# The last tile of a fused attention and expert block: filler products on TensorE, an earlier finish of tile T-2, and a different engine for one group of copies

## Chip, cores and metric

The kernel runs on one core of a Trainium2 chip. The metric is the device time of one execution in microseconds (us); the median of three runs is given, and beside it one profiled execution, from which all rows come.

## What is computed

The input x has 2 x 2048 rows of 1024 numbers. The reference, cut to what matters:

```python
h = layernorm(x)
q, k, v = (h @ w.T + b for w, b in ((wq, bq), (wk, bk), (wv, bv)))   # each (rows, 32 heads, 32)
scores = einsum('bshd,bstd->bsht', q, k) / sqrt(32)                  # heads against heads, per row
x = x + einsum('bsht,bstd->bshd', softmax(scores), v)
h = layernorm(x)
weights, selected = top_k(h @ gate_w.T, 2)                           # 2 of 8 experts
w_full = the softmax of the two weights, set at the selected experts
out = x + h @ base_w.T + base_b + 2.0 * lora(h, lora_A, lora_B, w_full)   # rank 16 for each expert
```

Attention goes over the 32 heads of one row, so rows do not depend on each other.

## The kernel before, in words

The 4096 rows are T = 32 tiles of 128. Every number that enters a wide product is split into two fp16 parts, a high and a low one, and a product is the sum of high x high, low x high and high x low (the weights' low parts of k, q and v are left out by a branch when they are all zero).

Each engine has its own instruction stream, written out by hand: `pipeline` (L371) calls `step` for tiles 0 and 1, loops over tiles 2 to T-2, calls `step` once more for the last tile with `nxt=False`, and then `tail`. The streams are held together by semaphores alone; an engine works strictly in its own order. In step t an engine works on the attention of tile t and on the second half (norm, gate, experts, base layer) of tile t-1. So when the steps are over, the tail has still to do the context and the whole second half of tile T-1, and the end of tile T-2.

The parts of the last step and the tail that the change and the prediction name:

- `spread_v` (L353) copies v's two parts onto a block diagonal, one group c of four copies (each 32 partitions x 512 fp16) at a time, all recorded at L357. In every step ScalarE makes groups 0 and 1, then, behind the high part of the probabilities (L755), group 2 (`C_ACT_LAST`); VectorE makes group 3 (`C_DVE`) behind the transpose of the probabilities, and then the probabilities' low part (L1201).
- `context` (L1387) on TensorE waits for all sixteen copies and for that low part, and multiplies: 96 small products, L1301.
- `gate_rest` (L990) on VectorE turns the gate's two best values into the rows `low` of tile T-2, its last instruction at L1011. `turn_low` (L1339, product at L1342) transposes them on TensorE, ScalarE copies them back (`low_copy`, L671), and `dense_lora` (L1354, products at L1359) adds them to the base layer's accumulators `dense_acc`.
- `attention_end` (L1027) on VectorE takes the context out of PSUM (transpose at L1031), adds the residual and takes the statistics of the second norm; `norm2` (L1044) writes the normed rows at L891. GpSimd's `base_bias` (L536, instruction at L539) waits for them too.
- `turn2` (L1321) transposes the normed rows on TensorE (L1309), ScalarE writes their high part (`x2_high`, L627, L633), VectorE their low part (`x2_low`, L968, L971).
- `finish` (L1017) on VectorE takes one half of a tile's output out of `dense_acc` (L1024) and frees that accumulator (`base_free`); SP stores the tile when both halves are done.
- The tail on TensorE then runs 32 wide products of the high part (`dense_terms`, L1369, recorded at L1374), waiting ahead of each half for `base_free` from tile T-2's `finish`; then `experts` (L1334 to L1336), 16 products of the low part (L1374), `turn_low` and `dense_lora` of tile T-1.

PSUM holds three accumulators `acc[0]` to `acc[2]` for the projections of k, q and v; VectorE's `add_bias` (L935) empties them. The second half of q is the last to use `acc[0]` in a step. `x_hi` and `w_hi[FIRST]` are the tile's high part and the high part of k's weights.

Of the kernel before, what the change touches and what calls it, by code (L numbers as in the profile page):

```python
# [34 lines left out]
KC = HID // P  # L35
HALF = 512
# [28 lines left out]
def block_kernel(nc, x, wT, agT, lora_b, biases, out):  # L65
    T = x.shape[0] // P
    with ExitStack() as ctx:
# [127 lines left out]
        x_hi = sb("x_hi", [P, KC, P], F16)  # L195
# [157 lines left out]
        def spread_v(copy, c):  # L353

            for j in range(NQ):
                src = v_parts_t[j * QD:(j + 1) * QD, c::NQ, :, :].rearrange("p t a c -> p a t c")
                copy(diag[c * QD:(c + 1) * QD, :, c, j::NQ, :], src).then_inc(vdiag_ready, 1)  # L357
# [207 lines left out]
        def _(act):  # L565
# [148 lines left out]
            def step(t, prev, nxt):  # L714
                if not prev:
                    return first_step()
                if nxt:
                    row_statistics(t + 1)
                    normalise_quads(t + 1)

                act.wait_ge(at_ready, t + 1)
                if prev:

                    act.wait_ge(vdiag_ready, 4 * NQ * t)
                nc.scalar.copy(k_parts[:, 0, :, :], turned3).then_inc(a_hi_ready, 1)
                x2_high(t - 1)

                act.wait_ge(bt_ready, t + 1)
                if prev:

                    act.wait_ge(ctx_acc, t)
                nc.scalar.copy(dense_parts[:, :, 0, :], turned3).then_inc(b_hi_ready, 1)  # L732

                act.wait_ge(vt_ready, t + 1)

                act.wait_ge(adiag_ready, 2 * 16 * NQ * (t + 1))
                nc.scalar.copy(v_parts_t[:, :, 0, :], turned3).then_inc(v_hi_ready, 1)  # L737
                if prev:
                    gate_exp(t - 1)

                act.wait_ge(shifted, t + 1)
                nc.scalar.activation(soft, soft, ACT.Exp, scale=score_undo[:, 0:1]).then_inc(exped, 1)

                act.wait_ge(v_lo_ready, t + 1)
                act.wait_ge(scored, t + 1)
                for c in C_ACT_FIRST[:1]:
                    spread_v(nc.scalar.copy, c)
                if nxt:
                    x1_high(t + 1)
                    low_copy(t - 1)  # L750
                for c in C_ACT_FIRST[1:]:
                    spread_v(nc.scalar.copy, c)

                act.wait_ge(pt_ready, t + 1)
                nc.scalar.copy(dense_parts[:, :, 0, :], turned3).then_inc(p_hi_ready, 1)  # L755
                for c in C_ACT_LAST:
                    spread_v(nc.scalar.copy, c)
                if prev and not nxt:
                    low_copy(t - 1)

# [8 lines left out]
        def _(dve):  # L769
# [198 lines left out]
            def x2_low(p):  # L968

                dve.wait_ge(x2hi_ready, p + 1)  # L970
                nc.vector.tensor_tensor(x2_lo, rows_ps, x2_hi, ALU.subtract).then_inc(x2lo_ready, 1)  # L971
# [45 lines left out]
            def finish(p, n, x1):  # L1017
                s = slice(n * HALF, (n + 1) * HALF)
                if n == 0:

                    dve.wait_ge(x1_biased, p + 1)
                    dve.wait_ge(y_stored, 16 * (p + 1))
                dve.wait_ge(base_acc, 2 * p + n + 1)
                nc.vector.scalar_tensor_tensor(out=y[:, s], in0=dense_acc[n][:, :], scalar=w_undo[:, BASE_:BASE_ + 1],  # L1024
                                               in1=x1[:, s], op0=ALU.mult, op1=ALU.add).then_inc(base_free, 1)
# [112 lines left out]
            def step(t, prev, nxt):  # L1138
                if not prev:
                    return first_step()  # L1140
                if prev:

                    dve.wait_ge(vt_ready, t)
                    add_bias(t, 0, FIRST, 0, a_acc, a_biased)
                    attention_end(t - 1, x1)
                    add_bias(t, 1, FIRST, 1, a_acc, a_biased)
                    norm2(t - 1, x1)
                    turn_first(t)

                    dve.wait_ge(at_ready, t + 1)  # L1150
                    add_bias(t, 0, SECOND, 2, b_acc, b_biased)
                    first_low(t)
                add_bias(t, 1, SECOND, 0, b_acc, b_biased)
                x2_low(t - 1)

                dve.wait_ge(b_biased, 2 * t + 2)
                dve.wait_ge(a_lo_ready, t + 1)
                nc.vector.transpose(turned.rearrange("p (t h) -> p h t", t=QD), ev_heads).then_inc(bt_ready, 1)  # L1158

                dve.wait_ge(bt_ready, t + 1)  # L1160
                add_bias(t, 0, "v", 1, v_acc, v_biased)
                if nxt:
                    turn_quads(t + 1)
                add_bias(t, 1, "v", 2, v_acc, v_biased)

                dve.wait_ge(v_biased, 2 * t + 2)
                dve.wait_ge(b_lo_ready, t + 1)
                nc.vector.transpose(turned.rearrange("p (t d) -> p d t", t=QD),  # L1168
                                    ev.rearrange("p (h d) -> p d h", h=HEADS)).then_inc(vt_ready, 1)
                if prev:  # L1170
                    gate_top(t - 1)

                dve.wait_ge(scored, t + 1)
                scores = attn_ps[:, :].rearrange("p (t c) -> p t c", t=QD)
                s3 = soft.rearrange("p (t c) -> p t c", t=QD)
                nc.vector.tensor_reduce(top[:, :], scores, AX.X, ALU.max).then_inc(top_ready, 1)
                dve.wait_ge(top_ready, t + 1)
                nc.vector.tensor_tensor(s3, scores, top[:, :].unsqueeze(2).to_broadcast([P, QD, QD]),
                                        ALU.subtract).then_inc(shifted, 1)
                if nxt:  # L1180
                    gate_rest(t - 1)

                dve.wait_ge(exped, t + 1)
                nc.vector.tensor_reduce(den[:, :], s3, AX.X, ALU.add).then_inc(den_ready, 1)
                dve.wait_ge(den_ready, t + 1)
                nc.vector.reciprocal(inv[:, :], den[:, :]).then_inc(inv_ready, 1)
                dve.wait_ge(inv_ready, t + 1)
                nc.vector.scalar_tensor_tensor(out=s3, in0=s3, scalar=2.0 ** A_SCALE_EXP,
                                               in1=inv[:, :].unsqueeze(2).to_broadcast([P, QD, QD]), op0=ALU.mult,
                                               op1=ALU.mult).then_inc(prob_ready, 1)  # L1190

                dve.wait_ge(prob_ready, t + 1)
                dve.wait_ge(v_lo_ready, t + 1)
                nc.vector.transpose(turned, soft).then_inc(pt_ready, 1)
                if nxt:
                    x1_low(t + 1)
                for c in C_DVE:
                    spread_v(nc.vector.tensor_copy, c)

                dve.wait_ge(p_hi_ready, t + 1)  # L1200
                nc.vector.tensor_tensor(dense_parts[:, :, 1, :], turned3, dense_parts[:, :, 0, :],  # L1201
                                        ALU.subtract).then_inc(p_lo_ready, 1)
                if not nxt:
                    gate_rest(t - 1)
                else:
                    finish(t - 1, 0, x1)
                    finish(t - 1, 1, x1)

            def tail(t):

                dve.wait_ge(pt_ready, t)
                attention_end(t - 1, x1_last)
                norm2(t - 1, x1_last)
                x2_low(t - 1)
                finish(t - 2, 0, x1)
                finish(t - 2, 1, x1)
                gate_top(t - 1)
                gate_rest(t - 1)
                finish(t - 1, 0, x1_last)
                finish(t - 1, 1, x1_last)  # L1220
# [5 lines left out]
        def _(pe):  # L1226
# [202 lines left out]
            def step(t, prev, nxt):  # L1429
# [40 lines left out]
                else:  # L1470
                    dense_halves(t - 1)

            def tail(t):
                context(t - 1)
                turn_low(t - 2)
                dense_lora(t - 2)
                turn2(t - 1)

                pe.wait_ge(x2hi_ready, t)
                for n in range(NB):  # L1480

                    pe.wait_ge(base_free, 2 * t - 1 + n)
                    dense_terms(n, 0, 2, True)
                experts(t - 1)
                for n in range(NB):
                    dense_terms(n, 2, 3, False)
                turn_low(t - 1)
                dense_lora(t - 1)
# [33 lines left out]
```

## Time and profile before

| | |
|---|---|
| median of three runs | 1341.43 us (1341.17 to 1341.87) |
| profiled execution, own time | 1342.09 us |
| its span in the trace | 1339.8 us |
| TensorE busy | 1276.6 us, 95% of the span |
| VectorE, ScalarE, GpSimd busy | 1113.1, 694.4, 274.0 us |
| mean granted TensorE clock | 0.983 of full speed |

The span is the time from the first to the last recorded instruction; the execution's own time is 2.29 us longer than its span. TensorE products are pipelined and their ends are modelled, so the distance from one start to the next is the better price of a product in a stream. The granted clock stands as a share of the full 2.4 GHz: 1.00 is that level, 0.50 is 1.2 GHz, and a value between them is a stretch in which it changed. In rows of the timeline the square bracket at the end says how long the engine had been idle and what ended that.

### The profile page before, as it was taken

Reading aid. Unit: us, or ns where it says so; the run is one execution under the profiler, and the core shown is the slowest. Engines: PE = TensorE matmul, PEld = TensorE weight load, DVE = VectorE, ACT = ScalarE, POOL = GpSimd, SP = SyncE. Lnnn points to the kernel's source line nnn. Section 1 sums busy time; section 2 is a strip of 40 time slices with the busy share of each in tenths; the row PEclk is TensorE's granted clock in tenths of the full one; section 3 lists DMA queues with packets and bytes.
Section 4 is the critical chain, followed back from the end, with each engine's and each line's share of the span. In section 5 each row is a group of like instructions: output and inputs, shape, how many; then the busy total and the mean of one; then the engine's idle time right before and its main releaser. Section 6 shows DMA issues by size and latency. Waiting matters only on the chain.

```text
span 1339.8 us, 29902 instructions
## 1 busy us (share of the span) xinstructions
PE 1276.6 (95%) x12260; PEld 669.7 (50%) x12260; DVE 1113.1 (83%) x1590; ACT 694.4 (52%) x1080; POOL 274.0 (20%) x301
## 2 busy tenths in 40 slices
PE   4766999999999999999999999999999999999996
PEld 1433555555555555555555555545555555455543
DVE  5877888888888888888888888888888888888873
ACT  6775545444555454445555544455455444554540
POOL 0021212222112122222121222222222221121120
PEclk9988999999999999999999999999999999999998
DMA  9532221233322212322222222322212233222110
GB/s 363 220 95 46 84 75 50 63 78 78 78 59 66 66 60 63 78 78 67 66 70 58 60 71 78 78 63 67 74 52 57 78 79 78 63 64 73 36 33 32
DMA packets 162008, 103.68 MB, mean 77 GB/s; under 512 B 135616, under 2 KB 136640, under 8 KB 161984
## 3 DMA queue, kind: packets, MB, share of 16 engines
q1 hardware_dynamic: 161984, 103.36, 28.0%
q8 instruction: 15, 0.25, 0.1%
q14 instruction: 9, 0.07, 0.0%
HBM read 69.78 MB, written 16.78 MB: 65 GB/s over the span
## 4 chain that ended last, share of the span: by engine, by line
PE 90%; DVE 4%; ACT 3%; issue 2%; DMA 0%; SPq 0%; POOL 0%; DVEq 0%; ACTq 0%; POOLq 0%
PE acc L1235 24%; PE acc L1244 24%; PE dense_acc L1351 23%; PE attn_ps L1301 7%; PE dense_acc L1359 4%; PE attn_ps L1309 2%; PE low_ps L1334 1%; PE low_ps L1336 1%; PE low_ps L1335 1%; ACT work L357 1%; PE dense_acc L1374 1%; ACT base_parts L575 1%; DVE v_parts L842 1%; DVE base_parts L842 1%; ACT w_hi_q L599 0%
## 5 line engine op out<-in xcount | busy, mean ns | idle before, releaser
L1351 PE MATMUL dense_acc<-base_parts,x 128*128 128x512 f16 x1488 | 329.8, 379 | 0.0
L357 ACT COPY work<-work 32x512 f16<-32x512 f16 x384 | 236.0, 614 | 8.6
L1351 PEld LDWEIGHTS dense_acc<-base_parts,x 128*128 128x128 f16 x1488 | 143.1, 98 | 167.0
L935 DVE SCALAR_TENSOR_TENSOR work<-acc,acc_to_a,biases_sb 128x512 f32<-128x512 f32 x192 | 143.6, 749 | 51.0 <-PE acc L1244 45.7
L1235 PE MATMUL acc<-w_hi_k,x_hi 128*128 128x512 f16 x496 | 119.2, 384 | 6.0 <-DVE x_lo L966 6.0
L1235 PE MATMUL acc<-w_hi_q,x_hi 128*128 128x512 f16 x496 | 118.8, 383 | 0.0
L1244 PE MATMUL acc<-w_hi_q,x_lo 128*128 128x512 f16 x496 | 118.3, 382 | 0.0
L1244 PE MATMUL acc<-w_hi_k,x_lo 128*128 128x512 f16 x496 | 117.7, 380 | 0.0
L1244 PE MATMUL acc<-v_parts,x_lo 128*128 128x512 f16 x496 | 117.2, 379 | 0.0
L1235 PE MATMUL acc<-v_parts,x_hi 128*128 128x512 f16 x496 | 117.2, 379 | 0.0
L527 POOL TENSOR_TENSOR work<-work 128x1024 f16<-128x1024 f32 x31 | 66.0, 2130 | 231.0 <-ACT work L732 231.0
L737 ACT CAST work<-work 128x1024 f16<-128x1024 f32 x31 | 32.4, 1045 | 148.2 <-DVE work L1168 148.2
L656 ACT COPY quad_stats<-low_ps 128x8 f32<-128x8 f32 x31 | 5.2, 166 | 195.7 <-PE low_ps L1318 195.7
L1301 PE MATMUL attn_ps<-work 128*32 128x128 f16 x6144 | 100.0, 222 | 5.6 <-ACT work L357 5.1
L1301 PEld LDWEIGHTS attn_ps<-work 128*32 128x32 f16 x6144 | 88.6, 98 | 22.9 <-issue 12.7
L505 POOL TENSOR_TENSOR columns<-columns 128x1 f32<-128x1 f32 x31 | 5.9, 191 | 459.6 <-ACT x_turned L650 452.8
L533 POOL TENSOR_TENSOR work<-work 128x1024 f16<-128x1024 f32 x32 | 68.1, 2128 | 116.7 <-ACT work L737 114.6
L732 ACT CAST work<-work 128x1024 f16<-128x1024 f32 x31 | 32.4, 1045 | 98.4 <-DVE work L1158 98.4
L539 POOL TENSOR_TENSOR work<-work,biases_sb 128x1024 f32<-128x1024 f32 x32 | 75.9, 2371 | 32.0 <-DVE work L891 32.0
L1031 DVE STREAM_TRANSPOSE work<-attn_ps 128x1024 f32<-128x1024 f32 x32 | 62.5, 1952 | 23.8 <-PE attn_ps L1301 23.8
L1235 PEld LDWEIGHTS acc<-w_hi_k,x_hi 128*128 128x128 f16 x496 | 46.3, 98 | 71.2 <-issue 24.9
L1244 PEld LDWEIGHTS acc<-w_hi_q,x_lo 128*128 128x128 f16 x496 | 48.9, 99 | 59.7 <-issue 2.1
(194 smaller groups left out, 2136.2 us busy)
## 6 DMA issues: line engine op xcount, KB each, us to landing
work<-x_dram SPq DMA_DIRECT2D x64, 512.0 KB, 3.7
work<-work SPq DMA_DIRECT2D x256, 64.0 KB, 2.0
work<-x_dram SPq DMA_DIRECT2D x124, 128.0 KB, 3.7
out_dram<-work SPq DMA_DIRECT2D x31, 512.0 KB, 2.9
work<-wT_dram SPq DMA_DIRECT2D x17, 512.0 KB, 5.8
v_parts<-wT_dram SPq DMA_DIRECT2D x8, 512.0 KB, 13.7
base_parts<-wT_dram SPq DMA_DIRECT2D x5, 512.0 KB, 11.3
biases_sb<-bias_dram SPq DMA_DIRECT2D x4, 512.0 KB, 8.0
```

The costliest lines, as they stand in the source:

```text
L357: copy(diag[c * QD:(c + 1) * QD, :, c, j::NQ, :], src).then_inc(vdiag_ready, 1)
L527: nc.gpsimd.tensor_tensor(dense_parts[:, :, 1, :], turned3, dense_parts[:, :, 0, :], ALU.subtract).then_inc(b_lo_ready, 1)
L533: nc.gpsimd.tensor_tensor(v_parts_t[:, :, 1, :], turned3, v_parts_t[:, :, 0, :], ALU.subtract).then_inc(v_lo_ready, 1)
L539: nc.gpsimd.tensor_tensor(x1, x1, bias["base"][:, :], ALU.add).then_inc(x1_biased, 1)
L732: nc.scalar.copy(dense_parts[:, :, 0, :], turned3).then_inc(b_hi_ready, 1)
L935: nc.vector.scalar_tensor_tensor(out=ev[:, s], in0=acc[bank][:, :], scalar=acc_to_a[:, i:i + 1], in1=bias[g][:, s], op0=ALU.mult, op1=ALU. ...
L1031: nc.vector.transpose(turned.rearrange("p (h d) -> p d h", h=HEADS), attn_ps[:, :].rearrange("p (t d) -> p d t", t=QD)).then_inc(ctx_turne ...
L1235: nc.tensor.matmul(dst, x_hi[:, k, :], w_hi[g][:, k, cols], start=(k == 0), stop=False)
L1244: mm = nc.tensor.matmul(dst, x_lo[:, k, :], w_hi[g][:, k, cols], start=False, stop=(k == KC - 1))
L1301: mm = nc.tensor.matmul(attn_ps[c * QD:(c + 1) * QD, i4 * P:(i4 + 1) * P], dense_parts[:, i, dense_part, :], diag[:, spread_part, :, i, :] ...
L1351: nc.tensor.matmul(dense_acc[n][:, :], rows_part[:, k, :], w_part[:, k, cols], start=(k == 0 and m == 0), stop=False)
L1359: nc.tensor.matmul(dense_acc[n][:, :], low[:, :], lora_up[:, n * HALF:(n + 1) * HALF], start=False, stop=True).then_inc(base_acc, 1)
```

## The change

Three edits, all of them in the last step and the tail.

1. In the last step group 2 of v's copies moves from ScalarE to VectorE, which makes it ahead of group 3.
2. VectorE's tail makes both halves of `finish(t - 2)` ahead of `x2_low(t - 1)` and no longer behind it.
3. TensorE's tail gets `keep_busy(n)`: n products of the shape of the wide ones, on the tile's old `x_hi` and k's weights, into `acc[0]`, each starting that accumulator anew; nothing reads them. There are 8 ahead of `context`, 16 between `dense_lora` and `turn2`, and 4 behind `turn2`, and ahead of the first a wait for the last `add_bias` from `acc[0]`.

```diff
                 act.wait_ge(pt_ready, t + 1)
                 nc.scalar.copy(dense_parts[:, :, 0, :], turned3).then_inc(p_hi_ready, 1)
-                for c in C_ACT_LAST:
-                    spread_v(nc.scalar.copy, c)
+                if nxt:
+                    for c in C_ACT_LAST:
+                        spread_v(nc.scalar.copy, c)
                 if prev and not nxt:
                     low_copy(t - 1)
...
-                for c in C_DVE:
+                for c in C_DVE if nxt else C_ACT_LAST + C_DVE:
                     spread_v(nc.vector.tensor_copy, c)
...
                 norm2(t - 1, x1_last)
-                x2_low(t - 1)
                 finish(t - 2, 0, x1)
                 finish(t - 2, 1, x1)
+                x2_low(t - 1)
                 gate_top(t - 1)
...
+            def keep_busy(n):
+
+                for i in range(n):
+                    nc.tensor.matmul(acc[0][:, :], x_hi[:, i % KC, :], w_hi[FIRST][:, i % KC, 0:HALF], start=True,
+                                     stop=True)
+
             def tail(t):
+
+                pe.wait_ge(b_biased, 2 * t)
+                keep_busy(KC)
                 context(t - 1)
                 turn_low(t - 2)
                 dense_lora(t - 2)
+                keep_busy(2 * KC)
                 turn2(t - 1)
+                keep_busy(KC // 2)
 
                 pe.wait_ge(x2hi_ready, t)
```

KC is 8 and HALF is 512, so a filler product has a stationary operand of 128 x 128 and a moving one of 128 x 512, in fp16.

## Rows read from the trace of the kernel before

**Rows 1.** The page: TensorE's busy time; its granted clock in 40 slices.
```profile
PE 1276.6 (95%) x12260; PEld 669.7 (50%) x12260; DVE 1113.1 (83%) x1590; ACT 694.4 (52%) x1080; POOL 274.0 (20%) x301
...
PEclk9988999999999999999999999999999999999998
```

**Rows 2.** The chain that ended last, merged: start, us, engine, tile, line, count.
```profile
1305.01 2.78 PE attn_ps L1301 x49
1307.87 1.95 DVE work L1031
1319.27 9.97 PE dense_acc L1374 x32
```

**Rows 3.** Windows of 0.4 us, TensorE: length, busy time (count), granted clock, DMA share, GB/s.
```profile
1304.60:1305.00 0.40, 0.00 (x0) 0.62 0.00 0
...
1307.80:1308.20 0.40, 0.37 (x1) 0.61 0.00 0
...
1314.60:1315.00 0.40, 0.40 (x4) 0.92 0.00 0
...
1325.00:1325.40 0.40, 0.40 (x2) 0.78 0.00 0
```

**Rows 4.** Timeline, last step's end: start, us, engine, line, operation, count, idle before.
```profile
1291.94 10.53 PE L1351 MATMUL dense_acc<-base_parts,x 128*128 128x512 f16 x48
...
1300.55 1.25 DVE L357 COPY work<-work 32x512 f16<-32x512 f16 x4
1301.36 1.04 ACT L755 CAST work<-work 128x1024 f16<-128x1024 f32 x1
1302.43 2.53 ACT L357 COPY work<-work 32x512 f16<-32x512 f16 x4
1302.43 1.23 DVE L1201 TENSOR_TENSOR work<-work 128x1024 f16<-128x1024 f32 x1 [0.63 <-ACT work L755]
...
1305.01 2.75 PE L1301 MATMUL attn_ps<-work 128*32 128x128 f16 x96 [2.54 <-ACT work L357]
1305.14 0.35 DVE L1011 SCALAR_TENSOR_TENSOR low<-low_ps,columns,best_no 128x128 f32<-128x128 f32 x1
```

**Rows 5.** Timeline of the tail, to the wide products.
```profile
1308.52 1.98 PE L1359 MATMUL dense_acc<-lora_up,low 128*128 128x512 f32 x4 [0.36 <-ACT low L674]
...
1313.66 0.81 DVE L891 TENSOR_SCALAR work<-work,mv,columns 128x1024 f32<-128x1024 f32 x1 [0.74 <-POOL columns L522]
...
1314.53 1.63 PE L1309 MATMUL attn_ps<-ident,work 128*128 128x128 f32 x8 [4.02 <-DVE work L891]
...
1316.20 1.01 ACT L633 CAST x<-attn_ps 128x1024 f16<-128x1024 f32 x1 [7.73 <-PE attn_ps L1309]
...
1318.38 1.40 DVE L1024 SCALAR_TENSOR_TENSOR work<-dense_acc,w_undo_bits,work 128x512 f32<-128x512 f32 x2
```

**Rows 6.** Timeline of the step before, where the granted clock is full throughout.
```profile
1269.36 1.52 PE L1301 MATMUL attn_ps<-work 128*32 128x128 f16 x96
...
1270.94 1.96 DVE L1031 STREAM_TRANSPOSE work<-attn_ps 128x1024 f32<-128x1024 f32 x1 [0.65 <-PE attn_ps L1301]
...
1281.19 1.04 PE L1309 MATMUL attn_ps<-ident,work 128*128 128x128 f32 x8
...
1281.69 0.75 DVE L935 SCALAR_TENSOR_TENSOR work<-acc,acc_to_a,biases_sb 128x512 f32<-128x512 f32 x1
```

**Rows 7.** Timeline of the tail, from the experts on.
```profile
1329.08 0.22 PE L1334 MATMUL low_ps<-ag_hi,x 128*128 128x136 f16 x1
...
1330.50 3.62 PE L1374 MATMUL dense_acc<-base_parts,x 128*128 128x512 f16 x16
...
1332.91 0.35 DVE L1011 SCALAR_TENSOR_TENSOR low<-low_ps,columns,best_no 128x128 f32<-128x128 f32 x1
...
1333.95 0.27 PE L1342 MATMUL low_ps<-ident,low 128*128 128x128 f32 x1
```

## The prediction

> **What bounds the kernel now.** I read the page first [rows 1]: TensorE is busy for 95% of the span and its granted clock is full in nearly every slice; the last slice alone among the late ones is short of it. The steps in the loop are therefore bound by TensorE, and the change touches none of them. Next comes the chain that ended last [rows 2]. Its last 35 us no longer run along TensorE alone: context products, then VectorE's transpose of them, then 32 wide products that take 9.97 us. So the tail is a relay from TensorE to VectorE and back, and each leg of it counts in full. The windows [rows 3] show where TensorE's clock went: full up to 1304.6, half from there to about 1308.0, half again from about 1314.9 to 1325.2. Both falls come after the engine has stood idle: the last step's products end at 1291.94 + 10.53 = 1302.47 [rows 4], and the products of L1359 end at 1310.5 with 4.02 us of waiting behind them [rows 5]. The timeline then gives each leg [rows 4, 5, 7], and the step before gives the same legs at the full clock [rows 6].
>
> **Copies of group 2.** In the old order the context waits 2.54 us for ScalarE, whose four copies end at 1302.43 + 2.53 = 1304.96; it starts at 1305.01 [rows 4]. On VectorE four such copies take 1.25 us, so eight end at 1300.55 + 2.50 = 1303.05. The high part of the probabilities is there at 1301.36 + 1.04 = 1302.40, so VectorE no longer waits for it, and its low part (1.23 us) runs from 1303.05 to 1304.28. The context can start at about 1304.33, 0.68 us earlier. If these copies cost on VectorE what they cost on ScalarE (0.63 us each), the low part would end at 1305.56, 0.6 us later than ScalarE's last copy does now, and VectorE's next work would come 1.9 us later than now; I take the VectorE row, the same function and shape, and keep the other end. Behind the copies on VectorE stands the rest of the gate for tile T-2: it ends now at 1305.14 + 0.35 = 1305.49 and shifts with the low part by 0.62 us, to 1306.11.
>
> **The first eight products.** The wait ahead of them asks for the last bias add from that accumulator, which ended at about 1281.69 + 0.75 = 1282.44 [rows 6], so it costs nothing. A wide product in a stream at the full clock costs 3.45 / 16 = 0.216 us (from 1330.50 to the next product at 1333.95 [rows 7]). Eight take 1.73 us, from about 1302.4 to 1304.1: covered by the wait for 1304.33, with 0.2 us to spare. If they keep the clock full, the context takes what it takes in the step before: VectorE's transpose starts 1270.94 - 1269.36 = 1.58 us after it [rows 6], not 1307.87 - 1305.01 = 2.86 us. The context would be out at 1305.91, and VectorE is free only at 1306.11, so what is late next is the gate on VectorE. L1031 starts at about 1306.11 in place of 1307.87 [rows 2]: **1.76 us** earlier. The normed rows follow through unchanged instructions and end at 1313.66 + 0.81 - 1.76 = 1312.71, and the transposes on TensorE start at about 1312.77, not 1314.53 [rows 5].
>
> **The sixteen products.** The rows `low` are ready at 1306.11, the context is by then over, and after the transpose (0.27 [rows 7]) and ScalarE's copy, with the handovers an estimate of 0.9 us together, L1359 starts at about 1307.0 and takes 1.98 us [rows 5]. Sixteen products then run to at most 1309.0 + 3.45 = 1312.45. The normed rows come at 1312.71, so they are covered with some 0.3 us to spare; what they overrun would delay the transposes by as much.
>
> **The transposes and the last four.** Eight transposes take 1.04 us at the full clock [rows 6] and 1.63 us in the tail now, where the clock falls under them [rows 3, 5]. Of the difference of 0.59 I take 0.5, as the first stationary load has no earlier product to hide under here. ScalarE's high part thus starts at about 1316.20 - 1.76 - 0.5 = 1313.94 and ends 1.01 later, at 1314.95 [rows 5]. Four products (0.86 us) lie inside that.
>
> **The moved finish.** It is two VectorE instructions, 1.40 us for both [rows 5], now right behind the normed rows: 1312.71 to 1314.1. They need L1359's products, done by 1309.0, the biased x1 of that tile and an earlier store, both a step old. SP's store of tile T-2, 512 KB, hangs on them and leaves some 4 us earlier; nothing shares its queue there. Behind them `x2_low` starts when ScalarE is done at 1314.95, so it is not late, and its reader, the experts, comes 7 us later. GpSimd's bias for the last tile starts with them and is read only at the end. In the old order the wide products wait for the first half of this finish (1318.38 + 0.7), though their rows were ready at 1316.20 + 1.01 = 1317.21 [rows 5]; in the new one they wait for the rows alone. They start at 1314.95 + 0.1 = 1315.05 in place of 1319.27 [rows 2]: **4.2 us** earlier, of which 1.76 from the context, 0.5 from the transposes and 1.9 from the order.
>
> **The wide products.** They take 1329.08 - 1319.27 = 9.81 us now [rows 2, 7], as the clock is low for the first 5.9 us of them [rows 3]. At the full clock 32 take 6.90. **2.9 us** more. From the experts on nothing is changed, and VectorE's gate there still ends (1332.91 + 0.35) before TensorE asks for it (1333.95) [rows 7].
>
> **The sum.** 4.2 + 2.9 = 7.1 us. The profiled execution of 1342.09 (span 1339.8) becomes 1335.0, and the median, 0.66 below it, 1341.43 - 7.1 = **1334.3 us**.
>
> **Weighing a rule against it.** All of it hangs on the clock, which here was lost twice after idle time [rows 3]. In the new tail the weakest place is from 1312.45 to 1315.05: some 0.3 us of waiting, 1.1 us of transposes, four products, 0.2 us of waiting. The rows show transposes at the full clock between wide products [rows 6], and transposes under which the clock was lost [rows 3, 5], but in that case 4.02 us of idle time stood ahead of them. The Trainium skill, "TensorE: Matmul & The Clock Gate", Part 4 on PE-mode transpose, says that transposes do not count as busy time for the clock as products do. By that rule these 1.1 us are as good as idle, and the sum would be the one of the first rival; no run here shows it yet.
>
> **Rivals.**
> - *The clock falls once more around the transposes*, because they and the waits beside them leave too little work there. For it speaks [rows 3], where it fell under the transposes; against it, that ahead of them stand sixteen products and no idle time. If the low stretch then covers as much of the wide products as now, they cost 9.81 us again: a gain of 4.2, **1337.2 us**. A low stretch like the first one, 3.2 us, takes 1.6 of the gain: 1335.9.
> - *The products don't do what they are for*: the clock falls at every place as now, and only the order helps. The context starts 0.68 us earlier but is slow, so the relay gains 0.68; the wide products gain another 1.9 from the order and none from the clock. A gain of 2.6, **1338.8 us**. Against it: products of this very shape run at the full clock throughout the step [rows 6, 7].
> - *The filler itself becomes the wait*, and the kernel is slower. TensorE takes its work in order, so the sixteen products stand ahead of the transposes. At half the clock L1359 takes 1.7 us more and they take 6.90: they end at 1309.0 + 1.7 + 6.90 = 1317.6, and the transposes start 3 us later than now. If the clock is low to the end of the wide products too, these take 13.8 us in place of 9.81; with the 1.9 from the order given back, that is 3.1 + 4.0 - 1.9 = 5.2 us slower, **1346.6 us**. It decides only if the clock is already low when the sixteen begin: at the full clock they end ahead of the normed rows. Against it: the longest wait between TensorE's work up to there is half a microsecond.
>
> **How the numbers follow.** A difference of 0.2%, 2.7 us, is about what a measurement can tell from none. My forecast gets 0.80, the first rival 0.12, the second 0.04, the third 0.04. Unknown terms inside the forecast: the handovers (0.3 either way), the transposes (0.5 less or 0.1 more), copies at ScalarE's price (which puts L1031 at 1307.39 and takes 1.3 of the gain), and the spread of the runs, 0.4. Together 1333.3 to 1336.0. Taking in the first rival leaves out under 0.1 in all: **1333.3 to 1337.3**. Faster by over 0.2%: the forecast and the first rival and a little of the second, 0.93; within: 0.03; slower: 0.04.
>
> **What would show it.** The context starts near 1304.3 at a granted clock of 1.00, ahead of it no ScalarE copy but eight of VectorE; L1031 is held up by VectorE's own gate and not by TensorE; the transposes start within 0.1 us of the normed rows; the wide products are released by ScalarE's L633 at about 1315.0, and 32 of them last 6.9 us; the end lies 10.7 us behind the first expert product, as now. I am wrong if any window from 1302 to 1322 shows a clock below 1.00, if the transposes wait for the sixteen, or if the copies on VectorE take more than 0.35 us each.

## The result, and the profile after

The changed kernel takes 1335.28 us in the median of six runs (1334.31 to 1336.34), the kernel before, with as many, 1341.47 us (1341.17 to 1342.56). The ratio is 0.9953, with a 95% interval of 0.9940 to 0.9966: faster by 6.2 us, 0.47%. The profiled execution took 1334.80 us, with a span of 1332.5 us, 7.3 us less than the span before.

The timeline of the changed kernel, from the last step's base products to the low part's products (lines behind the first edit are one higher than before; the fillers are recorded at L1477):

```profile
1291.86 10.53 PE L1352 MATMUL dense_acc<-base_parts,x 128*128 128x512 f16 x48
...
1300.47 2.51 DVE L357 COPY work<-work 32x512 f16<-32x512 f16 x8
...
1302.23 1.89 PE L1477 MATMUL acc<-w_hi_k,x_hi 128*128 128x512 f16 x8
1303.00 1.23 DVE L1202 TENSOR_TENSOR work<-work 128x1024 f16<-128x1024 f32 x1
...
1304.38 1.52 PE L1302 MATMUL attn_ps<-work 128*32 128x128 f16 x96 [0.26 <-DVE work L1202]
...
1305.72 0.35 DVE L1012 SCALAR_TENSOR_TENSOR low<-low_ps,columns,best_no 128x128 f32<-128x128 f32 x1
1306.01 1.95 DVE L1032 STREAM_TRANSPOSE work<-attn_ps 128x1024 f32<-128x1024 f32 x1
...
1306.81 1.98 PE L1360 MATMUL dense_acc<-lora_up,low 128*128 128x512 f32 x4 [0.35 <-ACT low L674]
...
1308.63 3.62 PE L1477 MATMUL acc<-w_hi_k,x_hi 128*128 128x512 f16 x16
...
1311.81 0.81 DVE L892 TENSOR_SCALAR work<-work,mv,columns 128x1024 f32<-128x1024 f32 x1 [0.74 <-POOL columns L522]
1312.54 1.40 DVE L1025 SCALAR_TENSOR_TENSOR work<-dense_acc,w_undo_bits,work 128x512 f32<-128x512 f32 x2
1312.67 1.09 PE L1310 MATMUL attn_ps<-ident,work 128*128 128x128 f32 x8 [0.43 <-DVE work L892]
...
1313.60 1.03 PE L1477 MATMUL acc<-w_hi_k,x_hi 128*128 128x512 f16 x4
1313.80 1.01 ACT L633 CAST x<-attn_ps 128x1024 f16<-128x1024 f32 x1 [7.05 <-PE attn_ps L1310]
...
1314.87 7.08 PE L1375 MATMUL dense_acc<-base_parts,x 128*128 128x512 f16 x32 [0.24 <-ACT x L633]
```

The reader is to see three things. The context waits 0.26 us for VectorE's low part where it waited 2.54 us for ScalarE [rows 4]. VectorE's L1032 has no idle time ahead of it: it follows the gate's L1012, so the gate and no longer TensorE is what came last. And the wide products are released by ScalarE's high part (`<-ACT x L633`) after 0.24 us, where the wait was for VectorE's finish [rows 5].

TensorE's windows of the changed kernel (length, busy time and count, granted clock, DMA share, GB/s):

```profile
1304.00:1308.00 4.00, 3.17 (x101) 1.00 0.02 4
1308.00:1312.00 4.00, 4.00 (x18) 1.00 0.00 0
1312.00:1316.00 4.00, 3.33 (x20) 1.00 0.31 120
1316.00:1320.00 4.00, 4.00 (x20) 1.00 0.04 15
```

The clock is full throughout; the two falls of [rows 3] are gone. The chain that ended last shows the same in its merged form, with the context gone from it and the wide products 2.9 us shorter than in [rows 2]:

```profile
1306.01 1.96 DVE work L1032
1314.87 7.08 PE dense_acc L1375 x32
```

### The profile page after: what moved, and what is told of

It reads as the page before. It is cut to its first block, busy times and chain, and to the rows that moved or that the text cites. A ratio compares the mean times of both kernels' runs of the same rounds, so it can differ in the third digit from the quotient of the medians.

```text
span 1332.5 us, 29958 instructions
## 1 busy us (share of the span) xinstructions
PE 1276.2 (96%) x12288; PEld 669.0 (50%) x12288; DVE 1114.2 (84%) x1594; ACT 692.1 (52%) x1076; POOL 273.5 (21%) x301
## 4 chain that ended last, share of the span: by engine, by line
PE 90%; DVE 4%; ACT 3%; issue 2%; DMA 0%; SPq 0%; POOL 0%; DVEq 0%; ACTq 0%; POOLq 0%
PE acc L1236 24%; PE acc L1245 24%; PE dense_acc L1352 24%; PE attn_ps L1302 7%; PE dense_acc L1360 4%; PE attn_ps L1310 2%; PE low_ps L1335 1%; PE low_ps L1337 1%; PE low_ps L1336 1%; PE dense_acc L1375 1%; ACT base_parts L575 1%; DVE v_parts L843 1%; DVE base_parts L843 1%; ACT work L357 1%; ACT w_hi_q L599 0%
## 5 line engine op out<-in xcount | busy, mean ns | idle before, releaser
L1032 DVE STREAM_TRANSPOSE work<-attn_ps 128x1024 f32<-128x1024 f32 x32 | 62.5, 1952 | 21.4 <-PE attn_ps L1302 21.4
```

What stands on the lines that cost most here:

```text
L1032: nc.vector.transpose(turned.rearrange("p (h d) -> p d h", h=HEADS), attn_ps[:, :].rearrange("p (t d) -> p d t", t=QD)).then_inc(ctx_turne ...
```

## The experiments

The start of the last step's 48 base products lies between 1291.25 and 1293.65 us in the profiles below, though no edit touches anything ahead of them. So I compare **end parts**: the span less the start of those 48 products. It is 1339.8 - 1291.94 = 47.9 us in the kernel before and 1332.5 - 1291.86 = 40.6 us in the changed one. Where medians are compared, the kernel before ran on the same chip beside each group of runs: its medians are 1340.88 us (27 runs), 1340.81 us (11) and 1340.76 us (15) in the three groups.

**The changed kernel once more** (`after_again`), with no edit.

> The changed kernel itself, to see what its runs differ by. In its first six runs the median is 6.2 us below the kernel before, while the profiled one ends 7.3 us earlier by span. Theory: the tail is the same in every run and the spread of 2 us comes from the steps before it (the first tiles, where TensorE's clock also falls); then a second profile shows the tail, from the end of the last step's products to the end, at 30.3 us again, and any difference lies before it. Rival: the clock is lost in the tail in some runs; then a run with a lower mean clock is 1.5 to 3 us longer.

Five runs, median 1335.14 us (1334.23 to 1335.83), ratio 0.9957 (0.9944 to 0.9971), 5.7 us faster. The second profile has a span of 1331.9 us with the 48 products at 1291.32: an end part of 40.6 us again, with a granted clock of 1.00 throughout. So two profiles out of two keep the clock; the difference in their spans lies ahead of the last step. The other runs were not profiled.

**The order alone** (`order_only`).

```diff
-                x2_low(t - 1)
                 finish(t - 2, 0, x1)
                 finish(t - 2, 1, x1)
+                x2_low(t - 1)
```

> The kernel before with nothing but both halves of the finish of tile T-2 ahead of the low rows. The wide products are then released by the high rows, 1.9 us earlier than before. Theory: the low stretch of the clock ends where it ended before, near 1325.2, so of the 1.9 us half is given back by wide products at half the clock: 0.9 to 1.0 us faster. Rival: the terms simply add, 1.9 us faster. Second rival: nothing is gained, as the low rows come later and the experts wait for them.

Median 1339.74 us of 11 runs, ratio 0.9990 (0.9981 to 0.9999), 1.1 us faster. Timeline of the run, the wide products:

```profile
1304.51 1.52 PE L1301 MATMUL attn_ps<-work 128*32 128x128 f16 x96 [2.53 <-ACT work L357]
...
1314.98 9.86 PE L1374 MATMUL dense_acc<-base_parts,x 128*128 128x512 f16 x32 [1.10 <-ACT x L633]
```

Its windows:

```profile
1316.00:1320.00 4.00, 4.00 (x11) 0.50 0.06 23
1320.00:1324.00 4.00, 4.00 (x18) 0.92 0.00 0
```

The wide products are released by ScalarE, as intended, but take 9.86 us: the window from 1316 to 1320 stands at a granted clock of 0.50. The end part is 1335.4 - 1291.45 = 44.0 us. It is to be held against the second profile of the kernel before (`before_look`, below), in which the clock also falls only once, late: counted from the 48 products, the wide products start 23.53 us in and there 25.50, the low stretch ends about 29.2 us in and there 29.1 (an estimate from the windows at 0.92 here and 0.66 there), and the end part is 0.9 us shorter. So half of the 1.9 us is given back, as the theory said, and the terms do not add. The first row of the timeline says something that I had not expected: the context runs in 1.52 us here, at the full clock, behind the same wait of 2.5 us that cost it the clock in the profile before [rows 4].

**The fillers alone** (`fill_only`, and `fill_look`, a second profile of the same kernel).

```diff
             def tail(t):
+                pe.wait_ge(b_biased, 2 * t)
+                keep_busy(KC)
                 context(t - 1)
                 turn_low(t - 2)
                 dense_lora(t - 2)
+                keep_busy(2 * KC)
                 turn2(t - 1)
+                keep_busy(KC // 2)
```

> The kernel before with the 28 filler products alone; copies and order as before. Theory: the clock stays full through the tail, the context starts at 1305.0 as before but is out after 1.6 us in place of 2.9, the transposes take 0.5 less, and the 32 wide products 6.9 us in place of 9.8: 4.5 to 4.9 us faster. The fillers are then some two thirds of the whole. Rival: without the earlier context a wait of 0.9 us is left behind the first eight and the clock falls there after all: 2 us faster or less.

> The 28 filler products alone once more, for its profile. In its first profile the clock was full throughout the tail and the tail was 32.9 us, 4.6 us shorter than in the profile of the kernel before, but the median of its runs is only 1.6 us below the kernel before, and most of its runs show a lower mean clock (0.986 to 0.988 in place of 0.990). Theory: in those runs the clock falls where TensorE still waits 2.25 us for the old order's finish, ahead of the wide products, and these then take 8 to 10 us: the tail is 34 to 36 us. Rival: the lower mean clock lies in the first tiles, and the tail is 32.9 us again.

Median 1339.28 us of 11 runs, ratio 0.9992 (0.9983 to 1.0001): 1.6 us below, and not clear of no difference. The expectation of 4.5 to 4.9 us failed by the medians, though the profile's end part, 1336.3 - 1293.11 = 43.2 us, is 4.7 us shorter than in the first profile of the kernel before, with the clock full throughout. Against the second profile of the kernel before (44.9 us, `before_look`) it is only 1.7 us shorter, which is what the medians say. The second profile of the fillers gave 43.2 us again, also at a mean clock of 0.990. In both the 48 products begin at 1293.0 to 1293.1, 1.2 to 1.8 us later than in the two profiles of the changed kernel, so part of what separates those medians may lie ahead of the last step. Whether runs with a lower mean clock also lose time in the tail was not seen and stays open. The legs that the fillers do not help are plain in the timeline of the first:

```profile
1306.18 1.52 PE L1301 MATMUL attn_ps<-work 128*32 128x128 f16 x96 [0.80 <-ACT work L357]
...
1318.66 7.07 PE L1374 MATMUL dense_acc<-base_parts,x 128*128 128x512 f16 x32 [2.25 <-DVE work L1024]
```

Counted from the 48 products the context starts 13.07 us in, 0.55 later than in the changed kernel (12.52), and the wide products 25.55 us in, 2.54 later than there (23.01). So at the full clock the copies are worth about 0.55 us and the order the other 2.0: close to the 0.68 and 1.9 of the prediction.

**The copies alone** (`copies_only`).

```diff
-                for c in C_ACT_LAST:
-                    spread_v(nc.scalar.copy, c)
+                if nxt:
+                    for c in C_ACT_LAST:
+                        spread_v(nc.scalar.copy, c)
...
-                for c in C_DVE:
+                for c in C_DVE if nxt else C_ACT_LAST + C_DVE:
```

> The kernel before with group 2 of the copies on VectorE in the last step, and nothing else. The context starts 0.6 to 0.7 us earlier, at the falling clock as before. Theory: the transposes then still run at the full clock, and the wide products start 1.2 us earlier but in the low stretch, half of which is given back: 0.6 us faster. Rival: the context's own wait is all that there is, and 0.7 us earlier at each leg gives 0.7; second rival: VectorE's gate is later by 0.6 us and takes it all, no change.

Median 1339.95 us of 11 runs, ratio 0.9993 (0.9984 to 1.0002): 0.9 us below, not clear of no difference; the three readings of the expectation cannot be told apart by it. Timeline of its profile, then a window:

```profile
1305.39 2.19 PE L1302 MATMUL attn_ps<-work 128*32 128x128 f16 x96 [1.99 <-DVE work L1202]
...
1314.32 1.97 PE L1310 MATMUL attn_ps<-ident,work 128*128 128x128 f32 x8 [3.46 <-DVE work L892]
```

```profile
1312.00:1316.00 4.00, 1.68 (x8) 0.61 0.00 0
```

Counted from the 48 products the context starts 12.53 us in, as in the changed kernel. But the clock falls during the context, and again ahead of the transposes, which take 1.97 us where the theory had them at the full clock. The end part is 1338.9 - 1292.86 = 46.0 us. The two profiles of the kernel before give 47.9 and 44.9 us, so this one does not tell what the copies are worth alone.

**The kernel before once more** (`before_look`).

> The kernel before once more, for its profile. Its runs lie between 1338.5 and 1343.4. Theory: its tail, 37.5 us in the first profile, differs from run to run by where the clock falls and rises, 34.5 to 38 us, so that the gain of the change by medians (5.7 to 6.2 us) is less than between the two profiles (7.2 us in the tail). Rival: the tail is 37.5 us again, and the runs differ by their first tiles alone.

1340.81 us, and an end part of 1338.5 - 1293.65 = 44.9 us in place of 47.9. Timeline of this second profile, then its windows:

```profile
1306.66 1.52 PE L1301 MATMUL attn_ps<-work 128*32 128x128 f16 x96 [2.47 <-ACT work L357]
...
1314.93 1.10 PE L1309 MATMUL attn_ps<-ident,work 128*128 128x128 f32 x8 [4.15 <-DVE work L891]
...
1319.15 8.81 PE L1374 MATMUL dense_acc<-base_parts,x 128*128 128x512 f16 x32 [3.11 <-DVE work L1024]
```

```profile
1304.00:1308.00 4.00, 1.53 (x97) 1.00 0.02 4
...
1312.00:1316.00 4.00, 1.07 (x8) 0.98 0.00 0
1316.00:1320.00 4.00, 0.89 (x4) 0.50 0.00 0
1320.00:1324.00 4.00, 4.00 (x14) 0.66 0.34 135
```

The waits are the same as in the first profile, 2.5, 4.2 and 3.1 us, but the clock falls only once, as the transposes end (0.98 in the window from 1312 to 1316). The context runs at the full clock, and the transposes take 1.10 us in place of 1.63. What the kernel before loses to the clock thus differs by 3 us between two executions, and the change gains 47.9 - 40.6 = 7.2 us on the one and 44.9 - 40.6 = 4.2 us on the other. The medians, 6.2 and 5.7 us, lie between; how often each kind of execution comes, two profiles do not tell.

**Without the eight, the sixteen, the four** (`no_8`, `no_16`, `no_4`): the changed kernel less one line of `tail` each.

```diff
-                keep_busy(KC)            # no_8
-                keep_busy(2 * KC)        # no_16
-                keep_busy(KC // 2)       # no_4
```

> The changed kernel without the eight products ahead of the context. Nothing wide then stands between the end of the last step's products and the context, 2.0 us. Theory: whether the clock falls there differs from run to run, as it did between the profile of the kernel before (fallen) and the run with the new order alone (not fallen); where it falls, the context takes 2.2 to 2.8 us in place of 1.5 and everything behind it is later by 0.5 to 1.2 us, and where it doesn't, nothing is lost: 0 to 1.2 us slower than the changed kernel, 0.4 in the middle. Rival: the eight are needed always, 1.2 us slower in every run.

> The changed kernel without the sixteen products between the lora products and the transposes. TensorE is then idle for 4 us ahead of the transposes. Theory: the clock falls in every run, there or soon after; it costs up to 0.6 us on the transposes and 1.7 to 3.4 us on the wide products: 2 to 3.5 us slower than the changed kernel. Rival: the four products behind the transposes keep the clock alone, and the sixteen are worth under 0.5 us.

> The changed kernel without the four products behind the transposes. From the end of the sixteen to the first wide product there are then only transposes, 1.1 us of 2.6. Theory (transposes keep the clock as products do): nothing is lost, within 0.3 us of the changed kernel, and the clock is full throughout the tail. Rival (the rule that transposes do not count): the clock falls at the first wide products in part of the runs, or all, and the median is 0.5 to 3 us slower.

| | median us (runs) | ratio to before | end part us | granted clock, end part |
|---|---|---|---|---|
| `no_8` | 1336.68 (5) | 0.9964 (0.9951 to 0.9978) | 42.8 | half from about 1304.8 to 1311.7 |
| `no_16` | 1337.02 (7) | 0.9974 (0.9963 to 0.9985) | 41.6 | half from about 1312.6 to 1316.0 |
| `no_4` | 1335.14 (5) | 0.9958 (0.9944 to 0.9971) | 40.6 | full |

Without the four nothing is lost: end part and median are those of the changed kernel. Without the sixteen the clock falls in the wait of 3.89 us, 0.6 us ahead of the transposes, and these take 1.97 us. The median is 1.9 us higher, just short of the 2 expected. The profile, of the fastest of the seven runs, loses only 0.9, as the clock is back for the wide products in it:

```profile
1313.21 1.97 PE L1310 MATMUL attn_ps<-ident,work 128*128 128x128 f32 x8 [3.89 <-DVE work L892]
...
1316.37 7.07 PE L1375 MATMUL dense_acc<-base_parts,x 128*128 128x512 f16 x32
```

Without the eight one run of five took 1334.40 us, as if nothing were missing, and the other four 1336.5 to 1337.1. That fits the theory's picture of a fall in some runs, though only one run, the slowest, was profiled. But the price, 1.5 us by median and 2.1 in the profile, is above its 1.2, and the timeline shows why:

```profile
1304.55 2.53 PE L1302 MATMUL attn_ps<-work 128*32 128x128 f16 x96 [1.99 <-DVE work L1202]
...
1307.84 3.78 PE L1360 MATMUL dense_acc<-lora_up,low 128*128 128x512 f32 x4 [0.36 <-ACT low L674]
...
1311.41 3.75 PE L1477 MATMUL acc<-w_hi_k,x_hi 128*128 128x512 f16 x16
1312.95 0.81 DVE L892 TENSOR_SCALAR work<-work,mv,columns 128x1024 f32<-128x1024 f32 x1 [0.74 <-POOL columns L522]
...
1315.00 1.04 PE L1310 MATMUL attn_ps<-ident,work 128*128 128x128 f32 x8
```

The low clock lasts through the lora products (3.78 us in place of 1.98), so the sixteen begin late and run past the normed rows, which are there at 1312.95 + 0.81 = 1313.76. The transposes start 1.24 us behind them, without idle time of TensorE: the filler itself is the wait, the mechanism of the third rival in small. By the times alone neither `no_8` nor `no_16` is clear of the changed kernel, as the intervals of their ratios overlap with its 0.9944 to 0.9971; that the eight and the sixteen keep the clock is read from the profiles.

**Transposes as filler** (`turns_for_16`).

```diff
-                keep_busy(2 * KC)
+                keep_turning(4 * KC)
...
+            def keep_turning(n):
+                for i in range(n):
+                    nc.tensor.transpose(acc[0][:, 0:P], lora_up[:, (i % KC) * P:(i % KC + 1) * P], ident[:, :])
```

> The changed kernel with 32 fp32 transposes of 128 x 128 in place of the sixteen products, into the same accumulator and about as long (3.5 to 4 us); nothing reads them. If transposes keep the clock as products do, it is the changed kernel again, within 0.5 us. If they do not count, it is the kernel without the sixteen: 2 to 3.5 us slower, and the granted clock falls around the transposes.

Median 1336.02 us of five runs (1335.01 to 1336.28), ratio 0.9962 (0.9949 to 0.9976), and an end part of 1333.0 - 1292.34 = 40.7 us, as in the changed kernel. Timeline and window of the run:

```profile
1309.11 3.66 PE L1483 MATMUL acc<-ident,lora_up 128*128 128x128 f32 x32
...
1313.16 1.09 PE L1310 MATMUL attn_ps<-ident,work 128*128 128x128 f32 x8 [0.39 <-DVE work L892]
```

```profile
1312.00:1316.00 4.00, 3.37 (x23) 1.00 0.18 74
```

Nothing but transposes runs from 1309.1 to 1314.1, and the clock stays full, where idle time in the same place lost it (`no_16`). The runs' median is 0.9 us above that of the changed kernel, where 0.5 was expected. The profile does not put this into the end part: its 48 products begin 0.5 to 1.0 us later than in the two profiles of the changed kernel, so its own excess lies ahead of the last step; the other runs were not profiled.

**Twice the sixteen** (`long_32`).

```diff
-                keep_busy(2 * KC)
+                keep_busy(4 * KC)
```

> The changed kernel with 32 products in place of the sixteen between the lora products and the transposes. Theory: the sixteen end 0.4 us ahead of the normed rows, so sixteen more, 3.45 us at the full clock, hold the transposes up by 2.9 to 3.1 us, and the end with them; the clock stays full. The tail is 33.2 us in place of 30.2. Rival: the time behind the sixteen has more room than the trace shows, and under 1 us is lost.

Median 1338.68 us of 10 runs, ratio 0.9983 (0.9974 to 0.9992), 3.5 us above the changed kernel, and an end part of 1336.9 - 1293.43 = 43.5 us, 2.9 more:

```profile
1310.20 7.07 PE L1477 MATMUL acc<-w_hi_k,x_hi 128*128 128x512 f16 x32
1313.35 0.81 DVE L892 TENSOR_SCALAR work<-work,mv,columns 128x1024 f32<-128x1024 f32 x1 [0.74 <-POOL columns L522]
...
1317.11 1.04 PE L1310 MATMUL attn_ps<-ident,work 128*128 128x128 f32 x8
```

The normed rows end at 1314.16 and the transposes start 2.95 us behind them. The sixteen end 0.4 us ahead of the normed rows in the changed kernel. Beyond that room each product more costs its full 0.216 us: sixteen more are 3.45 us, less 0.4 makes 3.1.

**A divided group** (`split_2_2`).

```diff
-                if nxt:
-                    for c in C_ACT_LAST:
-                        spread_v(nc.scalar.copy, c)
+                for c in C_ACT_LAST:
+                    spread_v(nc.scalar.copy, c, range(NQ) if nxt else range(2))
...
-                for c in C_DVE if nxt else C_ACT_LAST + C_DVE:
+                if not nxt:
+                    spread_v(nc.vector.tensor_copy, C_ACT_LAST[0], range(2, NQ))
+                for c in C_DVE:
                     spread_v(nc.vector.tensor_copy, c)
...
-                keep_busy(KC)
+                keep_busy(KC - 2)
```

`spread_v` takes the list of its copies as a third argument here.

> The changed kernel with group 2 of the copies divided in the last step: two of its four copies stay with ScalarE, behind the high part of the probabilities, and two go to VectorE ahead of group 3; the first filler has six products in place of eight. Theory: VectorE's six copies end 0.63 us earlier, ScalarE's two end at about the same time as the low part (1.23 us behind VectorE's copies), so context, gate and everything behind it come 0.6 to 0.7 us earlier and the tail, from the end of the last step's products to the end of the span, is 29.6 us in place of 30.2: 0.6 us faster than the changed kernel. Rival: ScalarE's two copies end after the low part, and the gain is under 0.3 us.

Median 1334.20 us of five runs (1333.57 to 1334.41), ratio 0.9951 (0.9937 to 0.9964), and an end part of 1331.9 - 1291.90 = 40.0 us, 0.6 less than the changed kernel:

```profile
1300.51 1.88 DVE L357 COPY work<-work 32x512 f16<-32x512 f16 x6
...
1302.38 1.26 ACT L357 COPY work<-work 32x512 f16<-32x512 f16 x2
1302.42 1.23 DVE L1203 TENSOR_TENSOR work<-work 128x1024 f16<-128x1024 f32 x1
...
1305.42 1.92 DVE L1031 STREAM_TRANSPOSE work<-attn_ps 128x1024 f32<-128x1024 f32 x1
```

ScalarE's two copies and the low part end together at about 1303.65. L1031 starts 13.52 us after the 48 products, in the changed kernel 14.15. By its profile this version beats both kernels; by the times it beats the kernel before clearly and the changed one by 0.9 to 1.1 us of medians, with intervals that overlap.

## Why the prediction was right, and where its size was off

*The copies, the gate, the first eight.* The context was forecast for 1304.33 and L1031 for 1306.11, held by the gate; they came at 1304.38 and 1306.01, held by the gate. `fill_only` sets the copies at 0.55 us, close to the 0.68 forecast.

*The sixteen and the transposes.* Forecast: the sixteen end at 1312.45 at the latest and the transposes start at 1312.77; measured 1312.25 and 1312.67. `long_32` shows that the room behind them is as small as it looked. ScalarE's high part was forecast for 1313.94 and started at 1313.80.

*The four.* Costed at nothing because covered, which they are; but they also bring nothing in the profile and the median of `no_4`.

*Order and wide products.* Forecast 1315.05 for the start and 6.9 us for 32 of them; measured 1314.87 and 1321.79 - 1314.87 = 6.92 us, the experts starting at 1321.79. From there to the end it is 10.7 us, as before. Between the two profiled executions the forecast was 7.1 us, the difference of the spans 7.3 us.

*Where it missed.* The step "the profiled execution of 1342.09 becomes 1335.0, and the median 1341.43 - 7.1 = 1334.3" carried a loss of one execution over to all. The terms that hang on the clock, 1.76 - 0.68 = 1.1 us of the context leg, 0.5 of the transposes and 2.9 of the wide products, were taken from a profile in which the clock fell twice. `before_look` has the same waits with one fall, and loses 3 us less: its wide products take 8.81 us, 1.7 us more than at the full clock (7.08), and its context and transposes lose next to nothing. By medians the gain was 6.2 us, and 5.7 us in the next group of runs, so the forecast lies 1.0 us under the median of 1335.28. The mechanism was right, and the clock's share in it was sized too large. The prediction's unknown terms allowed 0.4 us for the spread of the runs, where 27 runs of the kernel before lie between 1338.53 and 1342.71 us. That the median still lies within 1333.3 to 1336.0 is in part luck, as that width was meant for the handovers, the transposes and the price of the copies.

*The rivals.* The first, a fall around the transposes, did not come: both profiles of the changed kernel stand at 1.00 there. By the Trainium skill ("TensorE: Matmul & The Clock Gate", Part 4, PE-mode transpose) transposes do not count as busy time for the clock as products do. The trace disagrees here: through 5 us with nothing but fp32 transposes `turns_for_16` keeps a granted clock of 1.00. The second rival, fillers that do nothing, put the time at 1338.8 us with the clock falling at every place; both profiles of the changed kernel stand at 1.00 there, and the clock falls again in those of `no_8` and `no_16`, where a filler is missing. The third, the filler as the wait, does not occur in the changed kernel, but `no_8` shows it at 1.24 us and `long_32` at 2.95 us.

*The parts do not add.* One by one they are 1.1, 1.6 and 0.9 us by medians, 3.6 together, and the whole is 5.7 us in the same group of runs. The order alone gives half of its gain back to a low clock, the copies alone run into two falls of the clock, and the fillers alone leave TensorE waiting 2.25 us for a finish that comes late. At the full clock order and copies together are worth 43.2 - 40.6 = 2.6 us of end part, though the medians of `fill_only` and the changed kernel differ by 4.1. Where the other 1.5 us lie was not shown; the later start of the 48 products in both profiles of `fill_only` would cover it, if the other runs share it.

## What to carry to other kernels

A wait of TensorE costs twice: its own length, and, where the clock falls in it, half the speed of what comes next. Filler products on old data are free only while they end ahead of the operand that the real work waits for; size them from the trace with a few tenths to spare, and take away the waits that need no filler first. A loss to the clock read from one profile holds for that execution; take a second one before you carry it over to a median.

## What the runs showed of the hardware that was not expected

Behind the same wait of 2.5 us ahead of the context the clock fell in one execution of the same kernel and not in another: the context took 2.75 us in the first profile [rows 4] and 1.52 us in the second. Behind the wait ahead of the transposes (4.02 and 4.15 us) it fell in both, but early enough to slow them only in the first (1.63 and 1.10 us). And through 5 us with nothing but fp32 transposes (`turns_for_16`, 1309.1 to 1314.1) the granted clock stayed at 1.00.
